# Next graph's scores moved into the unit before, exponential ahead of ScalarE's other work, scores ordered by row-half pairs, and the last root on ScalarE

## The chip, the cores and the metric

The kernel runs as one program on the 8 cores of one Trainium2 chip. Each core works alone on its share of the graphs, and there is no traffic between cores. The metric is the device time in microseconds of the slowest core.

## The reference, cut to what matters

The input holds 64 graphs of 128 nodes with 512 features, and a 0/1 matrix per graph. Each core takes 8 graphs. For every graph the reference computes

```
h     = relu(layernorm(x))
edge  = norm1(attn(q(h),  k(h),     v(h),     mask = adj transposed) + h)
node  = norm2(h + attn(q2(h), ek(edge), ev(edge), mask = adj))
out   = x + norm3(node + w2 @ gelu(w1 @ node + b1) + b2)
```

with 8 heads of 64 features, softmax over masked scores, layer norms with a gain and a shift, an exact gelu, and 2048 inner features in the last stage. All is float32 in and out. Products with the weights are formed from operands split into a high and a low part, so each such product is three matmuls.

## The kernel before, in words

The 8 graphs of a core are two groups of 4. For each group two attention layers are computed (edge, then node), then both groups go through the feed-forward stage. A layer of a group is a *run*; there are four runs. In a run, the work on one graph is cut into two *units*: a unit is the four heads of one parity, that is, of one 64-row half of the feature tiles. A run has 8 units, numbered v = 0 to 7 in the code and 0 to 31 over all; units 2b and 2b + 1 belong to graph b.

The order of all work is written out once, as a list of steps (`attention_steps`, `ffn_steps`). Each engine walks the same list and does the steps that concern it, so the list sets the order on each engine's queue, and semaphores hold an engine until its operands are there. A unit goes through these steps:

- `scores` (TensorE, line 1046): for both units of a graph at once, eight matmuls over 64 rows. Unit parity 0 uses rows 0 to 63 and writes bank 0, parity 1 uses rows 64 to 127 and writes bank 1. The step is taken at even v. The first matmul of each parity waits on `s_masked` until VectorE has masked, and so read, what that bank held before: the unit of the same parity of the graph before.
- `shift` (VectorE): four maskings with a maximum (line 884, counted by `s_masked`), then the subtraction of the maximum (line 888).
- `exp` (ScalarE, line 751).
- `pt` (TensorE, line 1055): four transposes of the exponentials, and `pt_evac` (ScalarE, line 740), their copy. The steps of a unit's iteration take these two, and the next two, for the unit before.
- `half` (TensorE, line 1002): half a projection tile, six matmuls of 512 columns; this is filler work from a list, 1 to 3 halves per unit. `evac` copies a finished tile, on ScalarE (line 716) or VectorE (line 840).
- `av` (TensorE, line 1068): the values. `norm` (VectorE, lines 896 and 902): a reciprocal and a product. `add_h` (GpSimd, line 633): the residual.

At even v, ScalarE also normalises a finished row (`apply`, line 757) and recomputes h for the residual (`h_again`, line 746); both stand ahead of `exp` in its queue. In the last run, ScalarE and VectorE also split the feed-forward weights (`prep_hi`, `prep_lo`).

So the order of TensorE in the iteration of unit u is: scores of units u and u + 1 (if v is even), `pt` of u - 1, halves, `av` of u - 1. That of VectorE is: `shift` of u, some splits and copies, `norm` of u - 1.

The feed-forward stage ends with the second group's four graphs one after the other: last products (`late_down`, TensorE, line 1011), then on VectorE the residual (line 934), statistics and moments (lines 940, 947) and centring (line 955). The factor, 1 over the root of the variance, is made on GpSimd by a sum and a power (`moments`, lines 659 and 661). The graphs in `SHARED_OUTS`, the first two, are then scaled on ScalarE (line 791) and added on GpSimd (line 667), the last two are scaled and added on VectorE (line 963). SP stores each graph (line 579).

Of the kernel before, what the change touches and what calls it, by code (L numbers as in the profile page):

```python
# [26 lines left out]
ACT = mybir.ActivationFunctionType  # L27
# [3 lines left out]
P = 128  # L31
# [4 lines left out]
HU = H // 2  # L36
# [25 lines left out]
EARLY_UPS = 8  # L62
LATE_DOWNS = 4
LATE = GROUPS * FT - LATE_DOWNS
SHARED_OUTS = tuple((GROUPS - 1, b) for b in range(GB - 2))
WARM_UPS = 14
WARM_BETWEEN = 4
PREPS = 2 * FT
# [10 lines left out]
         + [("up", g, t) for g in range(GROUPS) for t in range(FT)])  # L79
TILE_NO = {tile: n for n, tile in enumerate(TILES)}  # L80

SCORE_ORDER = ((0, 0), (1, 0), (0, 1), (2, 0), (1, 1), (3, 0), (2, 1), (3, 1))
L0_HALVES = (2, 1, 2, 1, 2, 1, 2, 1)
L1_HALVES = (3, 2, 2, 2, 2, 2, 2, 3)
PREP_L1 = (0, 1, 2, 1, 2, 2, 0, 2)
# [4 lines left out]
def attention_steps(g):  # L90
# [22 lines left out]
    def finish(unit):  # L113
        out.extend([("pt", unit), ("pt_evac", unit)])
# [14 lines left out]
    for u in range(UNITS):  # L129
        layer, v = divmod(u, LAYER_UNITS)  # L130
        unit = g * UNITS + u
        run = 2 * g + layer
        if u == 0:
            tiles(L0_TILES)
        if u == LAYER_UNITS:
            if last:
                tiles([("up", t) for t in range(EARLY_UPS)], 0)
            else:
                tiles(FIRST_TILES, 1)
        if v % 2 == 0:  # L140
            out.append(("scores", unit))
        out.append(("shift", unit))
        if u == 6:
            out.append(("turned", "edge", g, 0))
        prep_lo()
        has_prev = v > 0 or (u == 0 and not first)
        if has_prev:
            finish(unit - 1)
        if v % 2 == 0:
            if v >= 4:  # L150
                out.append(("apply", run, v // 2 - 2))
            elif layer == 0 and not first:
                out.append(("apply", run - 1, v // 2 + 2))
        if v % 2 == 0:
            out.append(("h_again", run, v // 2))
        if first and u in (5, 7):
            out.append(("relu_x", (u - 5) // 2))
        out.append(("exp", unit))
        if v in (3, 5, 7):
            out.append(("ln_row", run, (v - 3) // 2))  # L160
        if u == 1 and not first:
            out.append(("ln_row", run - 1, 3))
        if (last and u == 2) or (first and u == LAYER_UNITS + 2):
            out.append(("mask", run + 1))
        if (first and u == LAYER_UNITS) or (last and u == 0):
            out.append(("load_adj", run + 1))
        if first and u in (2, 4):
            out.append(("ln_x", (u - 2) // 2))
        half(L0_HALVES[v] if layer == 0 else 2 if last else L1_HALVES[v])
        if last:  # L170
            prep(1 if layer == 0 else PREP_L1[v])
        if last and u == 7:
            out.append(("load_early",))
        if has_prev:
            values(unit - 1)
        if u == 0:
            out.append(("load_h", run, 1))
            if first:
                out.extend([("load_x", 0), ("load_x", 1)])
        if v >= 2 and v % 2 == 0:  # L180
            if v // 2 + 1 < GB:
                out.append(("load_h", run, v // 2 + 1))
            elif not (last and layer == 1):
                out.append(("load_h", run + 1, 0))
        if first and layer == 1 and v == 4:
            out.extend([("prep_load", 0), ("prep_load", 1)])
        if first and u == UNITS - 1:
            out.append(("keep_stats",))
        if layer == 0 and v in (5, 7):
            out.append(("turn", "edge", g, v // 2 - 2))  # L190
        if u == LAYER_UNITS - 1:

            tiles(BRIDGE_TILES)
            other = ("h", 1) if first else ("n2", 0)

            def load_x(b):
                if first:
                    out.append(("load_x", b))

            def next_x(step, b):  # L200
                if first:
                    out.append((step, b))

            out.append(("turned", "edge", g, 1))
            half(1)
            finish(unit)
            out.append(("apply", run, 2))
            half(2)
            values(unit)
            out.extend([("load_h", run + 1, 1), ("turn", "edge", g, 2), ("ln_row", run, 3), ("turned", "edge", g, 2)])  # L210
            if first:
                out.extend([("turn",) + other + (0,), ("turn",) + other + (1,)])
            load_x(2)
            load_x(3)
            prep_lo()
            half(2)
            out.append(("apply", run, 3))
            half(1)
            out.append(("turn", "edge", g, 3))
            if last:  # L220
                out.extend([("turn",) + other + (0,), ("turn",) + other + (1,)])
            out.append(("turned", "edge", g, 3))
            if last:
                prep(2)
            half(3)
            out.extend([("turned",) + other + (0,), ("turned",) + other + (1,)])
            prep_lo()
            next_x("ln_x", 2)
            next_x("ln_x", 3)
            half(2)  # L230
            next_x("relu_x", 2)
            next_x("relu_x", 3)
            if last:
                turn(*other, 2)
            half(2)
            if first:
                turn(*other, 2)
            if last:
                turn(*other, 3)
            half(2)  # L240
            if first:
                turn(*other, 3)
            else:
                prep(2)
            half(3)
# [15 lines left out]
def ffn_steps():  # L261
# [39 lines left out]
        if g == 1 and t == GB + 4:  # L301
            out.extend([("shift_x", 1, b) for b in range(GB)])
    for b in range(GB):
        out.extend([("late_down", b), ("add_res", 1, b), ("stats", 1, b), ("moments", 1, b)])
        if b:
            out.append(("out", 1, b - 1))
        out.append(("centre", 1, b))
    out.append(("out", 1, GB - 1))
    return out


# [22 lines left out]
def build(nc, x, adj_by_layer, w, cols, bias_rows, n2, w1, w2, ffn_cols, ffn_rows, out):  # L334
# [10 lines left out]
    with ctx:  # L345
# [13 lines left out]
        x_row = [sb(f"x_row{i}", [P, D]) for i in range(2)]  # L359
        ident = sb("ident", [P, P])  # L360
        val_v = sb("val_v", [P, GB, H, HV])
        neg_half = sb("neg_half", [P, 1])
        col, ffn_col, bias_up = sb("col", [P, 6, KT]), sb("ffn_col", [P, 2, KT]), sb("bias_up", [P, FT])
        peak, recip = sb("peak", [P, 2, HU]), sb("recip", [P, 2, HU])
        st_row, st_x = sb("st_row", [P, GB, 6]), sb("st_x", [P, GB, 6])
# [70 lines left out]


        s_const, s_ident0, s_ident, s_ones = sem("s_const"), sem("s_ident0"), sem("s_ident"), sem("s_ones")
        s_bias_ev = sem("s_bias_ev")
        s_first = [sem(f"s_first{k}") for k in range(KT)]  # L440
        s_stage = [sem(f"s_stage{i}") for i in range(3)]
        s_hi, s_lo = {who: sem(f"s_hi_{who}") for who in HI_BY}, {who: sem(f"s_lo_{who}") for who in LO_BY}
# [141 lines left out]
        def _(pool):  # L584
            nc.gpsimd.memset(ident[:, :], 0.0).then_inc(s_ident0, 1)
            nc.gpsimd.memset(neg_half[:, :], -0.5).then_inc(s_ident0, 1)
            pool.wait_ge(s_ident0, 2)
            nc.gpsimd.affine_select(out=ident[:, :], in_=ident[:, :], compare_op=ALU.not_equal, fill=1.0,
                                    base=0, pattern=[[-1, P]], channel_multiplier=1).then_inc(s_ident, 1)

# [27 lines left out]
            for step in steps:  # L618
# [27 lines left out]
                elif step[0] == "shift_x":  # L646
                    g, b = step[1:]
                    pool.wait_ge(s_res_in[b], g * 16 + 16)
                    nc.gpsimd.tensor_tensor(x_res[b], x_res[b], shift3[:, :], ALU.add).then_inc(s_xb, 1)
                elif step[0] == "moments":  # L650
                    g, b = step[1:]
                    n = g * GB + b
                    wait_alone(pool, s_mv_out, n + 1)
                    wait(pool, s_rstd_out, n)
                    if (g, b - 2) in SHARED_OUTS:
                        pool.wait_ge(s_scaled, b - 1)
                    else:
                        wait_alone(pool, s_out, n - 1)
                    nc.gpsimd.tensor_scalar(var_out[:, :], mv_out[:, b % 2, 1:2], LN_EPS, None, ALU.add).then_inc(s_var_out, 1)  # L659
                    pool.wait_ge(s_var_out, n + 1)  # L660
                    nc.gpsimd.tensor_tensor(rstd_out[:, b % 2:b % 2 + 1], var_out[:, :], neg_half[:, :],
                                            ALU.pow).then_inc(s_rstd_out, 1)
                elif step[0] == "out" and step[1:] in SHARED_OUTS:
                    g, b = step[1:]
                    pool.wait_ge(s_scaled, b + 1)
                    pool.wait_ge(s_xb, g * GB + b + 1)
                    nc.gpsimd.tensor_tensor(n_row[g][b], n_row[g][b], x_res[b], ALU.add).then_inc(s_out_shared, 1)  # L667

        @block.scalar
        def _(act):  # L670
# [66 lines left out]
            for step in steps:  # L737
# [36 lines left out]
                elif step[0] == "gelu":  # L774
# [6 lines left out]
                    else:  # L781
# [2 lines left out]
                        nc.scalar.activation(act_f(f), ps_tile[n % 2][:, :], ACT.Gelu,  # L784
                                             bias=bias_up[:, t:t + 1]).then_inc(s_gelu, 1)

                elif step[0] == "out" and step[1:] in SHARED_OUTS:
                    g, b = step[1:]
                    act.wait_ge(s_centred, g * GB + b + 1)
# [5 lines left out]
        def _(dve):  # L795
# [76 lines left out]
            for step in steps:  # L872
# [75 lines left out]
                elif step[0] == "centre":  # L948
# [4 lines left out]
                    if n == 0:  # L953
                        dve.wait_ge(s_rows, 16 * 5)
                    nc.vector.scalar_tensor_tensor(n_row[g][b], n_row[g][b], mv_out[:, b % 2, 0:1], gain3,
                                                   ALU.subtract, ALU.mult).then_inc(s_centred, 1)
                elif step[0] == "out" and step[1:] not in SHARED_OUTS:
                    g, b = step[1:]
                    n = g * GB + b
# [208 lines left out]
```

## Time and profile before

| | |
|---|---|
| median of 3 runs | 407.97 us (407.29 to 409.8) |
| the profiled execution, its own time | 407.63 us |
| its span on the slowest core | 405.9 us (all cores 403.9 to 405.9 us) |
| TensorE matmul busy | 391.9 us, 97% |
| VectorE, ScalarE, GpSimd busy | 234.2, 172.7, 105.4 us |
| share of TensorE in the chain that ended last | 85% |
| attention runs | about 40 to 250 us of the span, feed-forward after it |

Busy times overlap between engines and don't add up to the span. PE is TensorE's matmul, PEld its weight load, DVE is VectorE, ACT ScalarE, POOL GpSimd; SP issues the DMAs. L884 is line 884 of the kernel. A float32 matmul shows as two records, so the eight matmuls of a score step are 16. Where the profile says what an engine waited for, that stands in brackets, or behind the bar, as "idle before <- releaser".

### The profile page before, as it was taken

What the parts mean: (1) busy time and instruction counts of PE and PEld (TensorE: products, weight loads), DVE (VectorE), ACT (ScalarE), POOL (GpSimd) and SP (SyncE); (2) the same over time, 40 slices, a digit from 0 to 9 for tenths busy, and PEclk for the clock granted to TensorE, in tenths of its full rate; (3) what the DMA queues carried; (4) which work ended last, traced back from release to release, by engine and by line L of the source; (5) the groups of instructions that cost most, each with busy time, mean ns of one, the idle gap of its engine ahead of it and who ended that gap; (6) DMA issues with size and microseconds to landing.
All of it is one profiled execution on the core that took longest, in us unless ns stands there. A gap on an engine that the chain in (4) does not pass through costs nothing.

```text
span 405.9 us, 6058 instructions; the slowest of 8 cores (403.9 to 405.9 us)
## 1 busy us (share of the span) xinstructions
PE 391.9 (97%) x2132; PEld 329.1 (81%) x2132; DVE 234.2 (58%) x621; ACT 172.7 (43%) x306; POOL 105.4 (26%) x157
## 2 busy tenths in 40 slices
PE   8799999999999999999999999999999999999993
PEld 8588888878888888887888888788888888888882
DVE  4626767561455478965457765763892766322166
ACT  3548456635244557766635676532420111111110
POOL 4400043221023122221002322001980128900016
PEclk9999999999999999999999999999999999999998
DMA  7996001130003143462113423323300014100002
GB/s 197 249 250 237 2 27 28 30 101 0 2 26 98 58 105 105 84 181 51 53 52 78 112 74 78 106 76 130 105 0 0 27 52 94 38 0 2 0 0 103
DMA packets 18317, 30.55 MB, mean 75 GB/s; under 512 B 2032, under 2 KB 4080, under 8 KB 18288
## 3 DMA queue, kind: packets, MB, share of 16 engines
q1 hardware_dynamic: 18288, 30.18, 26.7%
q8 instruction: 17, 0.28, 0.3%
q14 instruction: 12, 0.10, 0.1%
HBM read 27.03 MB, written 3.15 MB: 74 GB/s over the span
## 4 chain that ended last, share of the span: by engine, by line
PE 85%; DMA 4%; POOL 3%; DVE 3%; ACT 2%; issue 1%; SPq 1%; POOLq 0%; DVEq 0%
PE bank L1002 50%; PE bank L1011 19%; PE bank L1068 6%; PE bank L1046 4%; PE bank L1055 4%; DMA proj_ek<-in_w_q 3%; PE bank L971 2%; DMA x_row<-in_ffn_w 1%; ACT row L757 1%; POOL w_q_lo L607 1%; POOL row L667 1%; POOL ln_row L596 1%; POOL var_out L659 0%; SPq L513 0%; ACT w_q_hi L702 0%
## 5 line engine op out<-in xcount | busy, mean ns | idle before, releaser
L633 POOL TENSOR_TENSOR row<-row,h_row 128x256 f32<-128x256 f32 x32 | 24.0, 749 | 135.1 <-DVE row L902 135.1
L784 ACT ACTIVATE proj_k<-bank,bias_up 128x512 f32<-128x512 f32 x24 | 16.6, 690 | 79.7 <-PE bank L1002 79.7
L1002 PE MATMUL bank<-hT_hi,w_q_hi 128*128 128x512 f32 x96 | 39.6, 413 | 1.8 <-DVE w_q_lo L823 1.5
L1002 PE MATMUL bank<-hT_hi,w_q_lo 128*128 128x512 f32 x96 | 37.7, 393 | 0.0
L1002 PE MATMUL bank<-hT_lo,w_q_hi 128*128 128x512 f32 x96 | 37.4, 390 | 0.0
L927 DVE CAST act_hi<-proj_k 128x512 fp32r<-128x512 f32 x24 | 15.0, 624 | 36.5 <-PE bank L1011 36.0
L740 ACT ACTIVATE probT<-bank 128x512 f32<-128x512 f32 x32 | 19.1, 597 | 31.5 <-PE bank L1055 31.2
L884 DVE CUSTOM_DVE_ANT_0 prob<-bank,mask 128x128 f32<-128x128 f32 x128 | 29.4, 286 | 4.3 <-PE bank L1046 4.3
L751 ACT ACTIVATE prob<-prob 128x512 f32<-128x512 f32 x32 | 20.0, 625 | 23.1 <-DVE prob L888 23.1
L896 DVE RECIPROCAL recip<-bank 128x4 f32<-128x4 f32 x32 | 5.6, 176 | 36.1 <-PE bank L1068 35.9
L888 DVE TENSOR_TENSOR prob<-prob,peak 128x512 f32<-128x512 f32 x32 | 23.6, 738 | 1.1
L659 POOL TENSOR_SCALAR var_out<-mv_out 128x1 f32<-128x1 f32 x8 | 5.1, 638 | 69.3 <-DVE mv_out L947 69.3
L1002 PEld LDWEIGHTS bank<-hT_hi,w_q_hi 128*128 128x128 f32 x96 | 18.1, 188 | 6.1 <-issue 1.9
L929 DVE TENSOR_TENSOR act_lo<-proj_k,act_hi 128x512 fp32r<-128x512 f32 x24 | 22.4, 935 | 0.8
L1002 PEld LDWEIGHTS bank<-hT_hi,w_q_lo 128*128 128x128 f32 x96 | 18.0, 188 | 4.1
L1055 PE MATMUL bank<-ident,prob 128*128 128x128 f32 x128 | 20.1, 280 | 0.9 <-ACT prob L751 0.9
L1002 PEld LDWEIGHTS bank<-hT_lo,w_q_hi 128*128 128x128 f32 x96 | 18.1, 189 | 3.1
L1002 PE MATMUL bank<-hT_hi,w_k_hi 128*128 128x512 f32 x48 | 19.4, 403 | 0.0
L1002 PE MATMUL bank<-hT_hi,w_k_lo 128*128 128x512 f32 x48 | 18.9, 393 | 0.0
L1002 PE MATMUL bank<-hT_lo,w_k_hi 128*128 128x512 f32 x48 | 18.7, 390 | 0.0
L1068 PEld LDWEIGHTS bank<-val_ev,probT 128*128 128x128 f32 x128 | 16.8, 191 | 1.3
L1068 PEld LDWEIGHTS bank<-val_v,probT 128*128 128x128 f32 x128 | 16.8, 191 | 1.3
(192 smaller groups left out, 1047.8 us busy)
## 6 DMA issues: line engine op xcount, KB each, us to landing
x_row<-in_ffn_w SPq DMA_DIRECT2D x32, 256.0 KB, 2.9
h_row<-in_x SPq DMA_DIRECT2D x18, 256.0 KB, 2.8
val_v<-in_x SPq DMA_DIRECT2D x8, 256.0 KB, 3.4
x_row<-in_x SPq DMA_DIRECT2D x6, 256.0 KB, 3.6
proj_q<-in_w_v SPq DMA_DIRECT2D x4, 256.0 KB, 6.8
proj_ek<-in_w_q SPq DMA_DIRECT2D x1, 1024.0 KB, 11.7
val_ev<-in_w_k SPq DMA_DIRECT2D x1, 1024.0 KB, 16.6
proj_q<-in_w_q SPq DMA_DIRECT2D x1, 1024.0 KB, 17.1
```

Source lines behind the costliest of these rows:

```text
L633: nc.gpsimd.tensor_tensor(dst, dst, parity_heads(h_row[b % 2][:, :], par), ALU.add).then_inc(s_add, 1)
L740: nc.scalar.activation(probT[:, :], ps_probT[:, :], ACT.Copy).then_inc(s_pt_evac, 1)
L751: nc.scalar.activation(prob[unit % 2][:, :], prob[unit % 2][:, :], ACT.Exp, scale=SCALE).then_inc(s_exp, 1)
L784: nc.scalar.activation(act_f(f), ps_tile[n % 2][:, :], ACT.Gelu, bias=bias_up[:, t:t + 1]).then_inc(s_gelu, 1)
L884: masked = nc.vector.tensor_tensor_reduce(dst[:, j, :], src[:, j, :], mask[layer][:, v // 2, :], 1.0, LOWEST, ALU.add, ALU.max, peak[:, un ...
L888: nc.vector.tensor_tensor(dst, dst, peak[:, unit % 2, :].unsqueeze(2).broadcast_to([P, HU, P]), ALU.subtract).then_inc(s_shift, 1)
L929: nc.vector.tensor_tensor(lo, act_f(f), hi.bitcast(F32), ALU.subtract).then_inc(s_act, 1)
L1002: last = nc.tensor.matmul(ps_tile[n % 2][:, :], lhsT, rhs, start=(k == 0 and i == 0), stop=(k == KT - 1 and i == 2))
L1011: mm = nc.tensor.matmul(ps_down[b][:, :], a[:, b * P:(b + 1) * P], c[t], start=(start and i == 0), stop=(stop and i == 2))
L1046: mm = nc.tensor.matmul(ps_scores[par][:, j * P:(j + 1) * P], q[half, j, b * P:(b + 1) * P], k[half, j, b * P:(b + 1) * P], start=True, st ...
L1055: last = nc.tensor.transpose(ps_probT[:, j * P:(j + 1) * P], prob[unit % 2][:, j * P:(j + 1) * P], ident[:, :])
L1068: last = nc.tensor.matmul(ps_av[par][:, j * HV:(j + 1) * HV], probT[:, j * P:(j + 1) * P], (val_ev if layer else val_v)[:, b, 2 * j + par, ...
```

## The change

Four edits, all in the order of steps but the last.

- In the iterations v = 1, 3, 5, the scores of the coming graph (units u + 1 and u + 2) are now taken behind `pt` of the unit before and ahead of the halves; the step at v = 2, 4, 6 is gone. The code of the step itself, its waits among it, is the same. At v = 0 the scores stay where they were.
- `exp` now comes right behind `pt_evac` where v is above 0, ahead of `apply`, `h_again` and `relu_x`. At v = 0 it stands behind `h_again`, as before.
- The eight score matmuls are ordered (0, 0), (0, 1), (1, 0), (1, 1), ..., so that the two row halves alternate all the way.
- For the second group's four graphs the factor is now made by a root on ScalarE (with the constant `eps` as its bias) and a reciprocal on VectorE, in a new step `invert` behind `centre`. The third graph joins `SHARED_OUTS`. Each graph's `out` comes right behind its `invert`.

```diff
-SHARED_OUTS = tuple((GROUPS - 1, b) for b in range(GB - 2))
+SHARED_OUTS = tuple((GROUPS - 1, b) for b in range(GB - 1))
...
-SCORE_ORDER = ((0, 0), (1, 0), (0, 1), (2, 0), (1, 1), (3, 0), (2, 1), (3, 1))
+SCORE_ORDER = tuple((j, par) for j in range(HU) for par in range(2))
...
-        if v % 2 == 0:
+        if v == 0:
             out.append(("scores", unit))
         out.append(("shift", unit))
...
         if has_prev:
             finish(unit - 1)
+        if v:
+            out.append(("exp", unit))
         if v % 2 == 0:
             if v >= 4:
                 out.append(("apply", run, v // 2 - 2))
...
         if v % 2 == 0:
             out.append(("h_again", run, v // 2))
+        if v == 0:
+            out.append(("exp", unit))
         if first and u in (5, 7):
             out.append(("relu_x", (u - 5) // 2))
-        out.append(("exp", unit))
...
+        if v in (1, 3, 5):
+            out.append(("scores", unit + 1))
         half(L0_HALVES[v] if layer == 0 else 2 if last else L1_HALVES[v])
...
     for b in range(GB):
-        out.extend([("late_down", b), ("add_res", 1, b), ("stats", 1, b), ("moments", 1, b)])
-        if b:
-            out.append(("out", 1, b - 1))
-        out.append(("centre", 1, b))
-    out.append(("out", 1, GB - 1))
+        out.extend([("late_down", b), ("add_res", 1, b), ("stats", 1, b), ("moments", 1, b), ("centre", 1, b),
+                    ("invert", 1, b), ("out", 1, b)])
...
-            pool.wait_ge(s_ident0, 2)
+            nc.gpsimd.memset(eps[:, :], LN_EPS).then_inc(s_ident0, 1)
+            pool.wait_ge(s_ident0, 3)
...
-                elif step[0] == "moments":
+                elif step[0] == "moments" and step[1] == 0:
...
+                elif step[0] == "moments" and step[1] == 1:
+
+                    n = GB + step[2]
+                    act.wait_ge(s_mv_out, n + 1)
+                    if step[2] == 0:
+                        act.wait_ge(s_ident, 1)
+                    act.wait_ge(s_rstd_out, n - 1)
+                    nc.scalar.activation(std_out[:, n % 2:n % 2 + 1], mv_out[:, n % 2, 1:2], ACT.Sqrt,
+                                         bias=eps[:, :]).then_inc(s_std_out, 1)
...
+                elif step[0] == "invert":
+
+                    g, b = step[1:]
+                    dve.wait_ge(s_std_out, b + 1)
+                    if b >= 2:
+                        dve.wait_ge(s_scaled, b - 1)
+                    nc.vector.reciprocal(rstd_out[:, b % 2:b % 2 + 1], std_out[:, b % 2:b % 2 + 1]).then_inc(s_rstd_out, 1)
```

## Rows read from the trace of the kernel before

**Rows 1.** The page, parts 1 and 5: busy time and the costliest groups of instructions.
```profile
PE 391.9 (97%) x2132; PEld 329.1 (81%) x2132; DVE 234.2 (58%) x621; ACT 172.7 (43%) x306; POOL 105.4 (26%) x157
...
L896 DVE RECIPROCAL recip<-bank 128x4 f32<-128x4 f32 x32 | 5.6, 176 | 36.1 <-PE bank L1068 35.9
...
L1055 PE MATMUL bank<-ident,prob 128*128 128x128 f32 x128 | 20.1, 280 | 0.9 <-ACT prob L751 0.9
```

**Rows 2.** Chain of waits, merged: start us, us, engine, tile, line, count.
```profile
103.08 4.33 PE bank L1002 x18
...
125.46 0.84 PE bank L1068 x8
126.30 0.44 PE bank L1055 x4
...
130.35 1.19 PE bank L1046 x16
131.55 0.58 PE bank L1055 x4
...
136.19 4.12 PE bank L1002 x18
```

**Rows 3.** TensorE's timeline, transposes of unit 12 and scores of unit 14.
```profile
126.14 0.60 PE L1055 MATMUL bank<-ident,prob 128*128 128x128 f32 x4
...
130.28 1.26 PE L1046 MATMUL bank<-proj_ek,proj_q 64*128 64x128 f32 x16
```

**Rows 4.** VectorE's timeline, normalising unit 11, last masking read of unit 13.
```profile
126.34 0.18 DVE L896 RECIPROCAL recip<-bank 128x4 f32<-128x4 f32 x1 [2.65 <-PE bank L1068]
...
127.74 0.08 DVE L884 DVE_READ_ACCUMULATOR2_ANT peak<- 128x1 f32 x1
```

**Rows 5.** Transposes and maskings at units 1, 9, 25, 29: durations, first and last start.
```profile
L1055 PE MATMUL bank<-ident,prob x4: 272/272/273, 45.0 to 45.3; 128*128 128x128 f32 x4
L884 DVE DVE_READ_ACCUMULATOR2_ANT peak<- x4: 83/84/85, 46.0 to 46.6; 128x1 f32 x4
...
L1055 PE MATMUL bank<-ident,prob x4: 270/272/272, 107.2 to 107.6; 128*128 128x128 f32 x4
L884 DVE DVE_READ_ACCUMULATOR2_ANT peak<- x4: 82/82/83, 106.9 to 107.5; 128x1 f32 x4
...
L1055 PE MATMUL bank<-ident,prob x4: 270/272/273, 207.8 to 208.2; 128*128 128x128 f32 x4
L884 DVE DVE_READ_ACCUMULATOR2_ANT peak<- x4: 82/83/83, 208.0 to 208.6; 128x1 f32 x4
...
L1055 PE MATMUL bank<-ident,prob x4: 272/273/328, 227.5 to 227.9; 128*128 128x128 f32 x4
L884 DVE DVE_READ_ACCUMULATOR2_ANT peak<- x4: 83/84/85, 227.7 to 228.3; 128x1 f32 x4
```

**Rows 6.** Timelines around unit 20: ScalarE's copy, VectorE's subtraction.
```profile
159.07 0.60 ACT L740 ACTIVATE probT<-bank 128x512 f32<-128x512 f32 x1 [1.05 <-PE bank L1055]
...
160.39 0.69 DVE L888 TENSOR_TENSOR prob<-prob,peak 128x512 f32<-128x512 f32 x1
```

**Rows 7.** Timelines: ScalarE's second table load, its last Gelu, the first last-group moments.
```profile
244.94 1.28 ACT L780 ACT_TABLE_LOAD   x1
246.23 0.63 ACT L780 ACTIVATE proj_k<-proj_k 128x512 f32<-128x512 f32 x1
...
387.76 0.69 ACT L784 ACTIVATE proj_k<-bank,bias_up 128x512 f32<-128x512 f32 x1 [2.03 <-PE bank L1002]
...
392.31 0.18 DVE L947 BATCH_NORM_AGGREGATE mv_out<-st_out 128x2 f32<-128x6 f32 x1 [0.20 <-DVE st_out L940]
```

**Rows 8.** Timelines of the end: GpSimd's last addition, VectorE's last moments and scaling.
```profile
399.44 1.26 POOL L667 TENSOR_TENSOR row<-row,val_v 128x512 f32<-128x512 f32 x1
...
400.48 0.18 DVE L947 BATCH_NORM_AGGREGATE mv_out<-st_out 128x2 f32<-128x6 f32 x1 [0.20 <-DVE st_out L940]
...
402.55 0.75 DVE L963 SCALAR_TENSOR_TENSOR row<-row,rstd_out,val_v 128x512 f32<-128x512 f32 x1 [0.52 <-DVE row L955]
```

More of the change, by code:

```diff
@@ L361, in build @@
         val_v = sb("val_v", [P, GB, H, HV])
-        neg_half = sb("neg_half", [P, 1])
+        neg_half, eps, std_out = sb("neg_half", [P, 1]), sb("eps", [P, 1]), sb("std_out", [P, 2])
         col, ffn_col, bias_up = sb("col", [P, 6, KT]), sb("ffn_col", [P, 2, KT]), sb("bias_up", [P, FT])
@@ L438, in build @@
         s_const, s_ident0, s_ident, s_ones = sem("s_const"), sem("s_ident0"), sem("s_ident"), sem("s_ones")
-        s_bias_ev = sem("s_bias_ev")
+        s_bias_ev, s_std_out = sem("s_bias_ev"), sem("s_std_out")
         s_first = [sem(f"s_first{k}") for k in range(KT)]
@@ L654, in _ @@
                     wait(pool, s_rstd_out, n)
[L655 to L658, printed above, removed]
+                    wait_alone(pool, s_out, n - 1)
                     nc.gpsimd.tensor_scalar(var_out[:, :], mv_out[:, b % 2, 1:2], LN_EPS, None, ALU.add).then_inc(s_var_out, 1)
```

## The prediction

> **What bounds the kernel now.** I read the page first. TensorE is busy for 391.9 of 405.9 us [rows 1], so what counts is what TensorE does, and every moment in which it has nothing to do. Next I took the chain of waits, merged, in the middle of an attention stage [rows 2]: what is to be seen there is that TensorE's pieces follow each other without a gap, one unit after another: transposes 0.44 us, tiles, values 0.84 us, and once per graph the scores, 1.19 us. Then I put the timelines of TensorE and VectorE side by side at the same place [rows 3, 4]. VectorE is not late there: its reciprocal sits idle until TensorE's values are done, 2.65 us in this row, and 35.9 us over all 32 units [rows 1, 4]. So VectorE runs in lockstep behind TensorE, and whatever TensorE is made to wait for on VectorE costs TensorE time at once. That is the point on which the change turns.
>
> **What the moved scores wait for.** One score step writes two banks, one for the first unit of the coming graph and one for the second. Its second bank is still held by the second unit of the graph before, until VectorE has masked that unit's scores (`s_masked`). Today the step comes a whole unit later, when the masking is long past. In the changed order TensorE comes to it straight behind the first unit's transposes. On VectorE, however, the masking of the second unit stands behind `norm` of the unit before the first, and this starts when TensorE has finished those values, just ahead of the same transposes.
>
> The clock times of one such place, the units 11 to 13: TensorE ends the values at 126.30 [rows 2], runs the transposes of unit 12 and ends them at 126.14 + 0.60 = 126.74 [rows 3]. The scores would start 0.07 us before that end, as they do behind the values (130.28 against 130.35 [rows 2, 3]), so at 126.67. VectorE starts its reciprocal at 126.34 and ends the last of the four maskings at 127.74 + 0.08 = 127.82 [rows 4]. TensorE hears of it some 0.05 us later (VectorE's reciprocal took 0.04 us to follow TensorE [rows 2, 4]). The wait is 127.87 - 126.67 = **1.20 us**.
>
> There are 12 such places (v = 1, 3, 5 in four runs). In eight of them (all v = 3 and 5 but the last run's v = 5, and v = 1 of the third run) the distance from the last transpose to the masks is this one to a tenth: 8 x 1.20 = 9.6 us. The other four I read singly, from the last start of the transposes plus 0.20 (0.27 of the matmul, less 0.07) and the last accumulator read plus 0.13 [rows 5]: unit 1, 46.6 + 0.13 against 45.3 + 0.20, 1.23 us (VectorE copies a value tile first); unit 9, 107.63 against 107.8, nothing; unit 25, 208.73 against 208.4, 0.33 us; unit 29, 228.43 against 228.1, 0.33 us. Sum of the waits: 9.6 + 1.23 + 0.66 = **+11.5 us**.
>
> How much of a step stands behind the wait is not shown by the trace. If the first bank's matmuls ran on during it, what is left is eight passes of 0.11 us (the rate of four transposes in 0.44 us [rows 2]), 0.88 instead of 1.19 us: the place costs 1.20 - 0.31 = 0.9 us. If the wait breaks up the pairing of the halves, 16 passes of 0.11 us follow it, 1.76 us, and the place costs 1.8 us. I take 1.20, since by the new order the other half of the very first pair is what waits, and nearly all stands behind it.
>
> Queued behind the waiting matmul are the tiles of that unit, then its values; for these ScalarE's copy of the transposed weights, VectorE's `norm` and GpSimd's addition wait. All of them are idle today and simply come later, so the cost is not multiplied. Nor does the wait shrink by itself: its start and its end both follow from the same values of TensorE.
>
> **Scores by row-half pairs.** All 16 steps get the new order. Sixteen passes of 0.27 us lie in 1.26 us [rows 3], so the two halves overlap already. Eight passes a half need 7 x 0.11 = 0.77 us from first start to last, and 0.1 more for a first pass of a switched array, 0.87; measured are 1.26 - 0.27 = 0.99. I take -0.1 us a step, **-1.6 us**; the bounds are 0 and 1.19 - 0.88 = 0.31 us (-4.9).
>
> **What stands behind a score step** changes: tiles in place of transposes. Transposes behind scores take 0.58 instead of 0.44 us, and three half tiles behind scores 4.33 instead of 4.12 us [rows 2]. So the switch costs 0.21 instead of 0.14 us, for 12 steps **+0.8 us**, between 0 and +2.5.
>
> **Exponential ahead.** TensorE waits for an exponential 0.9 us in the whole program [rows 1], in the last run, where ScalarE does other work first. That wait goes, but what follows it is the place at unit 29, whose wait ends when VectorE does and not sooner: most comes back there. I take **-0.3 us** (0 to -0.9). In the graphs where VectorE is late, ScalarE will now sit idle: at unit 20 it ends its copy at 159.67 and the exponential can't start before VectorE's subtraction ends at 161.08 [rows 6]. 1.4 us later are then the normalised row, the activated input, the evacuation of a tile and the copy of the next transposes. What hides this is TensorE's own new wait of 1.20 us ahead of the values that need that copy; without that cover it could cost up to 1.4 us at each of three units.
>
> **The end.** The last graph's factor goes from GpSimd (a sum, then a power) to a root on ScalarE and a reciprocal on VectorE. Now the last scaling waits for that power and starts at 402.55 [rows 8]. After: the moments start at 400.48 [rows 8]; centring follows when they are done, 0.18 us and 0.04 to hear of it, so from 400.70 to 401.45 (it takes 0.75 us, as the last scaling does), because the third graph's scaling no longer stands between them. The root lies beside the centring; the trace shows none, but even the 0.63 us of a wide activation [rows 7] fits beside 0.75. The reciprocal takes 0.18 us [rows 1], the scaling starts 0.1 us behind it, at 401.7 instead of 402.55: **-0.9 us**. Its DMA is issued and lands that much sooner. The third graph now ends in ScalarE's scaling and an addition of 1.26 us on GpSimd; the second graph's starts at 399.44 today behind GpSimd's share of the factors [rows 8], and as this goes, the third's can end near 401. VectorE has one reciprocal more per graph, and room for it: the moments come every (400.48 - 392.31) / 3 = 2.72 us [rows 7, 8], the pace of TensorE.
>
> The root needs another function table. In this trace a table load takes 1.28 us, and the activation behind it starts as it ends (244.94 + 1.28, 246.23 [rows 7]). ScalarE's last Gelu ends at 387.76 + 0.69 = 388.45, the first moments at 392.31 + 0.18 = 392.49 [rows 7]: 4.0 us, so the load is free if it is issued behind the Gelu. The Trainium skill (ScalarE: Activation LUTs, What ACT_TABLE_LOAD costs) adds a drain of about 1.38 us to it, 2.66 us for a switch. No drain is seen in these rows, and both would fit into the 4.0 us; only with the load held behind the moments would the Trainium skill's 2.66 us make the end 1.0 us later instead of 0.9 earlier.
>
> The third constant (one more GpSimd memset) is covered by the wait for the first weights. Removed from GpSimd are eight small instructions, moved past its queue nothing; SP issues the same DMAs in the same order, no step that loads is moved.
>
> **Sum.** 11.5 - 1.6 + 0.8 - 0.3 - 0.9 = +9.5 us. The profiled execution took 407.63 us (its span of 405.9 and 1.7 around it): 417.1. The median of the runs is 0.34 above it, so **417.4 us**.
>
> **Rivals.**
> - *Not slower.* VectorE has the second unit masked before the first unit's transposes end, as it has at unit 9 [rows 5], and TensorE never waits; what is left are the gains, -2.0 us: 405.9 us. For it speaks only that unit 9 shows the case; against it the order of VectorE's steps (the masks stand behind the values) and eight equal distances. It decides if no more than one place of the twelve waits for 1.2 us. 8%.
> - *The first bank runs ahead* during the wait, 0.9 us a place instead of 1.20 at nine places: -2.7 us, 414.7 us. For it speaks that the two halves overlap as they do [rows 3]. 12%.
> - *ScalarE blocks.* The late copies at the three units around unit 20 come through to TensorE: +4.2 us, 421.6 us. Against it the cover above. 5%.
> - *The root's table load is exposed* behind the first moments: 392.49 + 0.05 + 1.28 = 393.8, and the root behind it, against 393.3, when VectorE has centred and wants it. At most 0.8 us of the 0.9 is lost, if it is kept to the last graph: 418.2 us. 5%.
>
> **Numbers.** The forecast has 70%. Its own range, by the prices of the waits (0.9 to 1.8), the pairing and the switch, is 414.5 to 420.5. With the first bank running ahead the range is **413.5 to 420.5**, and leaves out the not slower case, the blocked ScalarE and the edges. About 1% (4 us) is what a measurement can tell from no change. Faster by over 1%: only if the pairing gains twice its price as well, 2%; within 1%: the rest of the first rival and a small part of the others, 8%; slower by over 1%: 90%.
>
> **What would show it.** In the profile after: in idle times before TensorE's score line VectorE's masking as releaser, about 11 us in 10 or 11 times, longest 1.2 to 1.3 us; the idle of VectorE before the masks (`prob <- bank`) gone; the score step without a wait 0.1 us shorter; TensorE's busy time hardly changed, but spread over a longer span; the last scaling some 1.2 us behind the last moments instead of 2.07; the table load between the last Gelu and the first root. If TensorE shows no idle time at its score line, the argument is wrong from its second part on.

## The result and the profile after

The changed kernel takes 419.89 us (median of three runs, 419.61 to 420.36; 420.12 with a fourth of 471.34), the kernel before 408.88 us (four runs): a ratio of 1.0287, 95% interval 1.026 to 1.0315, or +11.7 us. A run now and then, of any kernel, is some per cent longer, with the cores of one die at a lower granted clock (0.82 to 0.87 in the fourth run), and the ratios and times here and below leave such runs out. Forecast were 417.4 us and +9.5 us. The sign, the wait and its place came as forecast. 3.2 us of the loss belong to a term that the sum did not have; the terms that it had come to some 1 us less than forecast, which is about what the runs can tell.

The page of the changed kernel, slowest core, parts 1 and 5:

```profile
PE 398.6 (95%) x2132; PEld 329.8 (79%) x2132; DVE 234.5 (56%) x624; ACT 175.3 (42%) x312; POOL 101.7 (24%) x151
...
L905 DVE RECIPROCAL recip<-bank 128x4 f32<-128x4 f32 x32 | 5.8, 180 | 49.0 <-PE bank L1084 48.6
L893 DVE CUSTOM_DVE_ANT_0 prob<-bank,mask 128x128 f32<-128x128 f32 x128 | 29.3, 284 | 1.2 <-PE bank L1062 1.2
...
L1071 PE MATMUL bank<-ident,prob 128*128 128x128 f32 x128 | 19.4, 274 | 0.0
```

Against [rows 1] these things move. VectorE is idle 49.0 instead of 36.1 us ahead of its reciprocal, though the change gives it no less to do: it waits for a TensorE that is itself held up. Ahead of its masks 1.2 us of idle time are left of 4.3; the forecast had them gone. The transposes wait for no exponential any more (0.0 instead of 0.9). And TensorE is busy 6.7 us longer with the same 2132 matmuls, which the forecast had not expected.

The wait one unit pair ahead of the place that the prediction worked through, at the scores behind unit 10's transposes (at the prediction's own place, behind unit 12's, the step takes 2.08 us, the same within 0.01): TensorE's timeline, then VectorE's, on core 0 (start us, us, engine, line, operation, tile, count, and in brackets the idle time before it and its releaser):

```profile
118.95 0.60 PE L1071 MATMUL bank<-ident,prob 128*128 128x128 f32 x4
119.48 0.49 PE L1062 MATMUL bank<-proj_ek,proj_q 64*128 64x128 f32 x2
120.69 1.16 PE L1062 MATMUL bank<-proj_ek,proj_q 64*128 64x128 f32 x14 [0.72 <-DVE peak L893]
121.78 0.50 PE L1018 MATMUL bank<-hT_hi,w_q_hi 128*128 128x512 f32 x1
```

```profile
119.15 0.18 DVE L905 RECIPROCAL recip<-bank 128x4 f32<-128x4 f32 x1 [1.42 <-PE bank L1084]
119.37 0.42 DVE L911 TENSOR_TENSOR row<-bank,recip 128x256 f32<-128x256 f32 x1
119.71 0.28 DVE L893 CUSTOM_DVE_ANT_0 prob<-bank,mask 128x128 f32<-128x128 f32 x1
...
120.55 0.08 DVE L893 DVE_READ_ACCUMULATOR2_ANT peak<- 128x1 f32 x1
```

The order is the one that the prediction gave for its place: reciprocal, `norm`, four masks, then the scores go on, 0.06 us after the last mask's read ends at 120.63. Two passes slip in at 119.48, ahead of the wait, so the profile shows only 0.72 us of idle time. The whole cost shows in the step's length. From the first start to the last it takes 2.09 us here and 0.89 us where it doesn't wait: 1.20 us, as forecast. TensorE's waits on core 0 (us in total, times, longest):

```profile
PE bank L1062 <- DVE peak L893: 7.2, 10, 0.8
```

Ten times was right; 11 us in all and a longest of 1.2 to 1.3 us were not, since 0.48 us of each place are booked as busy time of those two passes: 10 x 0.48 = 4.8 us, less 16 x 0.1 for the shorter steps, is 3.2 of the 6.7 us by which the busy time rose. Most of the rest lies in the feed-forward stage, as the experiments show.

The end, slowest core, timelines of ScalarE and of VectorE:

```profile
400.23 0.69 ACT L784 ACTIVATE proj_k<-bank,bias_up 128x512 f32<-128x512 f32 x1 [2.11 <-PE bank L1018]
400.94 1.28 ACT L794 ACT_TABLE_LOAD   x1
405.01 0.29 ACT L794 ACTIVATE std_out<-mv_out,eps 128x1 f32<-128x1 f32 x1 [2.79 <-DVE mv_out L956]
```

```profile
404.79 0.18 DVE L956 BATCH_NORM_AGGREGATE mv_out<-st_out 128x2 f32<-128x6 f32 x1 [0.20 <-DVE st_out L949]
...
413.15 0.18 DVE L956 BATCH_NORM_AGGREGATE mv_out<-st_out 128x2 f32<-128x6 f32 x1 [0.20 <-DVE st_out L949]
413.37 0.78 DVE L964 SCALAR_TENSOR_TENSOR row<-row,mv_out,x_row 128x512 f32<-128x512 f32 x1
414.07 0.15 DVE L972 RECIPROCAL rstd_out<-std_out 128x1 f32<-128x1 f32 x1
414.32 0.75 DVE L979 SCALAR_TENSOR_TENSOR row<-row,rstd_out,val_v 128x512 f32<-128x512 f32 x1
```

The last scaling starts 1.17 us behind the last moments instead of 2.07 [rows 8], and the table load lies behind the last Gelu, free. One number in this fence was the clue to the missing term: the first and the fourth moments are 8.36 us apart, 2.79 us a graph, where the kernel before had 2.72 [rows 7, 8]. The last graphs come at TensorE's pace, and the change has nothing there for TensorE to do.

### The profile page after: what moved, and what is told of

It reads as the page before. It is cut to its first block and busy times, and to the rows that moved or that the text cites. A ratio compares the mean times of both kernels' runs of the same rounds, so it can differ in the third digit from the quotient of the medians.

```text
span 417.6 us, 6060 instructions; the slowest of 8 cores (416.2 to 417.6 us)
## 1 busy us (share of the span) xinstructions
PE 398.6 (95%) x2132; PEld 329.8 (79%) x2132; DVE 234.5 (56%) x624; ACT 175.3 (42%) x312; POOL 101.7 (24%) x151
## 5 line engine op out<-in xcount | busy, mean ns | idle before, releaser
L936 DVE CAST act_hi<-proj_k 128x512 fp32r<-128x512 f32 x24 | 16.4, 685 | 37.1 <-PE bank L1027 36.5
L897 DVE TENSOR_TENSOR prob<-prob,peak 128x512 f32<-128x512 f32 x32 | 22.1, 692 | 1.1
L757 ACT ACTIVATE row<-row,ln_row 128x512 f32<-128x512 f32 x16 | 13.0, 810 | 8.8 <-POOL ln_row L601 8.8
```

The lines of the kernel that those rows point to most:

```text
L757: nc.scalar.activation(row[b][:, :], row[b][:, :], ACT.Identity, bias=ln_row[:, b, 1:2], scale=ln_row[:, b, 0:1]).then_inc(s_apply, 1)
L897: nc.vector.tensor_tensor(dst, dst, peak[:, unit % 2, :].unsqueeze(2).broadcast_to([P, HU, P]), ALU.subtract).then_inc(s_shift, 1)
L936: nc.vector.tensor_copy(hi, act_f(f)).then_inc(s_act_hi, 1)
```

## The experiments

Times of several rounds come with their interval against the kernel before on the same chip. "The attention stage" is the time from the first scores to the end of the last unit's values, median of the cores; "the last 500" is the time from the first to the last start of TensorE's last 500 matmuls. In the kernel before these are 205.2 and 112.6 us, in the changed one 215.0 and 115.2.

**The kernel before again, another chip.**

> The kernel of before, unchanged, for its trace on this chip. In the trace of the changed kernel the matmuls of the feed-forward stage follow each other at 0.233 us, in that of before at 0.227 us, on all cores, though the change touches none of them; over that stage this is some 3 us that the prediction did not have. Theory A, it comes with the change (new small tensors in SBUF, another program): here 0.227 us. Theory B, it belongs to the execution or the chip: here either pace, and then the same pace in the other kernels of this call.

408.7 us, attention 204.7, last 500 112.6 us. The next two runs, on the same chip, take 112.6 and 115.2 us for the last 500: the slower pace comes from the kernel, not from the chip or the execution.

**The moved scores alone**, on the kernel before.

```diff
-        if v % 2 == 0:
+        if v == 0:
             out.append(("scores", unit))
...
+        if v in (1, 3, 5):
+            out.append(("scores", unit + 1))
         half(...)
```

> The kernel before with the moved scores alone: the step at v = 2, 4, 6 goes to v = 1, 3, 5 ahead of the halves; old order of the matmuls, old place of the exponential, old end. Theory waits: TensorE waits for the masks at 10 to 11 places of up to 1.2 us, so 11 to 12 us slower than before, feed-forward stage unchanged. Rival, the first bank runs ahead during the wait: 8.5 to 9.5 us slower. Rival, the waits are not what costs (the cost lies in the exponential or the end): within 2 us of before.

420.12 us, ratio 1.0275 (1.0252 to 1.0299): +11.2 us, all in the attention stage (216.0). The rivals in which the waits are not what costs (within 2 us of before) and in which the first bank runs ahead (8.5 to 9.5 us) are gone. That this part alone costs nearly what the whole change costs is chance: the rest of the change has a loss and gains that nearly cancel, as the next runs show.

**The changed kernel with the scores back in their old place.**

```diff
-        if v == 0:
+        if v % 2 == 0:
             out.append(("scores", unit))
...
-        if v in (1, 3, 5):
-            out.append(("scores", unit + 1))
```

> The changed kernel with the scores put back to v = 0, 2, 4, 6; pairs, exponential ahead and the new end stay. Theory waits: all of the loss goes and the small gains are left, pairs 1.6, exponential 0.9 and end 0.9, so 2 to 3.5 us faster than before (0.992 to 0.995). Theory A on the pace of the feed-forward stage (it comes with the new tensors): 3 us of that are eaten, so equal to before, and 0.233 us a matmul in the stage. Theory B: the pace of the kernel before on this chip.

408.67 us, ratio 0.9986 (0.9966 to 1.0005). The attention stage falls to 202.6 us, 2.6 below the kernel before, and yet the time is that of before: the last 500 take 115.2 us. The rest of the change holds a loss of its own.

**The second unit's masks ahead of `norm`**, in the changed kernel, at nine of the places that wait.

```diff
-        out.append(("shift", unit))
+        if v not in (3, 5) and not (v == 1 and u == 1 and not first):
+            out.append(("shift", unit))
...
+        if v in (2, 4) or (u == 0 and not first):
+            out.append(("shift", unit + 1))
```

> The changed kernel, in which VectorE masks the second unit of a graph (shift) ahead of the normalising of the unit before (norm), at nine of the eleven places that wait; the scores stay moved. Theory waits: VectorE idles there now, so the masks are done before the transposes end and the nine waits of 1.2 us go: about 10.5 us faster than the changed kernel, 1 us either side of before. Rival, the cost is the place of the scores itself (the switch of the array, the order of TensorE's work): it stays, at least 8 us slower than before. Rival, the late normalising now holds the values: half of the gain is lost.

411.26 us, ratio 1.0051 (1.0032 to 1.007). Only VectorE's order differs from the changed kernel's, and 9.6 us are gone (1.0051 against 1.0287); TensorE's waits at the score line shrink from ten to one (releaser: us in total, times):

```profile
  DVE peak L896: 0.8, 1
```

So it is VectorE's order that the moved scores run into, and not the move by itself.

**The two small tensors alone**, unused, in the kernel before.

```diff
-        neg_half = sb("neg_half", [P, 1])
+        neg_half, eps, std_out = sb("neg_half", [P, 1]), sb("eps", [P, 1]), sb("std_out", [P, 2])
```

> The kernel before with two unused small tensors, where the changed kernel has eps and std_out; every later tensor moves by 64 or 128 bytes, no instruction is added. The moved scores alone left the feed-forward stage at 0.227 us a matmul, the kernels with the new end had 0.233 on all cores. Theory layout: the moved operands cost it, so 0.233 us here and about 3 us slower than before. Theory program: the added instructions (or the functions of the new end) do it, so 0.227 us here and no difference.

412.09 us, ratio 1.0089 (1.0058 to 1.0121), +3.6 us; attention unchanged (204.9), last 500 115.2 us. No instruction differs. What differs is where the tensors behind them lie: the small ones move by 64 bytes a partition, those aligned to 128 bytes (`LINE`) by 128.

**Scores back, the small tensors packed** into one behind the last small one, so that nothing else moves.

```diff
-        neg_half, eps, std_out = sb("neg_half", [P, 1]), sb("eps", [P, 1]), sb("std_out", [P, 2])
+        neg_half = sb("neg_half", [P, 1])
...
+        root = sb("root", [P, 3])
+        eps, std_out = root[:, 0:1], root[:, 1:3]
```

> The changed kernel with the scores put back, as before, and eps and std_out packed into a gap between two tensors, so that every other tensor lies where it lay in the kernel before. Theory layout: 0.227 us a matmul again, 3 us less than with the tensors in between, so 3 to 4 us faster than before (0.990 to 0.993). Theory program: 0.233 us a matmul, equal to before.

405.70 us, ratio 0.9913 (0.9898 to 0.9928), last 500 112.6 us: the rest of the change gains 3.6 us once the tensors stay in place, and this beats the kernel before.

**The row-half pairs alone**, in the kernel before.

```diff
-SCORE_ORDER = ((0, 0), (1, 0), (0, 1), (2, 0), (1, 1), (3, 0), (2, 1), (3, 1))
+SCORE_ORDER = tuple((j, par) for j in range(HU) for par in range(2))
```

> The kernel before with the new order of the eight score matmuls alone. By the prediction 0.1 us for each of 16 steps: 1.6 us faster (0.996); if the overlap of the halves was complete already, no difference; if the pairs gain their upper bound, 4.9 us faster.

408.02 us, ratio 0.9968 (0.9951 to 0.9984): -1.3 us, 0.99 to 0.89 us a step.

**Packed, with the moved scores behind the unit's tiles** instead of ahead of them.

```diff
+        half(L0_HALVES[v] if layer == 0 else 2 if last else L1_HALVES[v])
         if v in (1, 3, 5):
             out.append(("scores", unit + 1))
-        half(L0_HALVES[v] if layer == 0 else 2 if last else L1_HALVES[v])
```

> The changed kernel with the moved scores one step later, behind the halves of the same unit and ahead of its values, and the new tensors packed as above. Theory waits: the half tiles take 1.4 us or more, so the masks are done when TensorE comes to the scores, and no wait is left but at the first units of a run: within 1.5 us of the kernel with the scores put back and packed. Rival, the cost is that the scores come early at all: 5 us or more slower than that one.

405.24 us, ratio 0.9915 (0.9884 to 0.9947). TensorE never waits at its score line, since its tiles give VectorE time to mask. The gain over the scores in their old place (405.70, ratio 0.9913) is within what these runs can tell. No version that ran has a lower median.

**The whole change, packed** in the same way.

> The whole change, with the two added small tensors packed into one behind the last small tensor (rstd_out), so that no other tensor moves. My theory: the layout is a cost by itself, and what is left is the forecast's own sum with the wait as the run of the moved scores alone measured it: +10.8 for the scores, -1.3 for the pairs, -0.9 for the end, so about 8.5 us over before, ratio 1.021 (1.017 to 1.025), and the last 500 matmuls stand 0.2266 us apart again (112.6 us from first to last). Rival (the slower feed-forward comes from the new end or from the steps that the change reorders there, not from addresses): 0.231 us apart (115.2 us), ratio 1.0287.

417.13 us, ratio 1.0207 (1.0179 to 1.0234), last 500 112.6 us, attention 215.0. Only the place of two small tensors, and so of those behind them, differs from the changed kernel: its own steps cost +8.5 us (7.3 to 9.6), that place the other 3.2.

**Which of the moved tensors counts**: one unused tensor in the kernel before, in three places, 128 bytes a partition.

```diff
+        pad = sb("pad", [P, 32], F32, ctx, LINE)
         act_hi = [...]        # here, or ahead of w2_end, or ahead of nT_b
```

> The kernel before with one unused tensor of 128 bytes a partition ahead of act_hi, after the attention tensors: only act_hi, act_lo, w2_end, nT_b and shift3 move, by 128 bytes; small tensors and attention tensors stay. Theory (the place of the feed-forward's large operands sets the pace): the last 500 matmuls take 115.2 us, the time rises by about 3 us to 411.7. Rival (the small tensors' 64 bytes, which ScalarE's and VectorE's operands include, do it): 112.6 us, time as before (408.7).

> The kernel before with the same unused tensor ahead of w2_end: w2_end, nT_b and shift3 move by 128 bytes, act_hi and act_lo stay. If the streamed operands' own place counts: 115.2 us for the last 500 matmuls. If the place of what ScalarE and VectorE write meanwhile (act_hi, act_lo) counts: 112.6. If their distance from the streamed operands counts: something between, or 115.2.

> The kernel before with the same unused tensor ahead of nT_b alone: nT_b and shift3 move. In the second group of graphs every up matmul streams nT_b (12 of 24 matmuls of a unit). If the streamed operand's own place counts, about the up matmuls' share of the loss shows, half of 2.6 us or more (113.9 us or above for the last 500); if not, 112.6.

411.53, 411.08 and 410.02 us; the last 500 take 115.2, 114.5 and 114.0 us (one trace each, its eight cores within 0.06 us of each other). The chain of waits, merged (start us, us, engine, tile, line, count; twelve matmuls a step), of the kernel before run again (L1002 is the up line, L1011 the down line), of the one with `nT_b` alone moved, and of the one with `act`, `w2_end` and `nT_b` moved (L1003 up, L1012 down):

```profile
336.80 2.72 PE bank L1011 x12
...
339.52 2.72 PE bank L1002 x12
```

```profile
339.84 2.79 PE bank L1003 x12
342.63 2.73 PE bank L1012 x12
345.36 2.79 PE bank L1003 x12
```

```profile
309.95 2.76 PE bank L1012 x12
...
343.40 2.80 PE bank L1012 x12
346.20 2.80 PE bank L1003 x12
```

The kernel before needs 2.72 us in both kinds of step. With `nT_b` moved, the up steps that stream it take 2.79 us and the down steps between them, which have nothing moved, 2.73. With `act` moved too, the down steps take 2.80 us though the second weights that they stream (`w_ek`, `w_ev`) stay where they were: a moved stationary operand does the same as a moved streamed one. So a matmul gets slower when one of its operands is moved and the other is not.

**A tensor of 256 bytes in the first of those places, and one of 128 ahead of everything.**

```diff
+        pad = sb("pad", [P, 64], F32, ctx, LINE)   # ahead of act_hi
...
+        pad = sb("pad", [P, 32], F32, ctx, LINE)   # ahead of w_hi, the first tensor
```

> The kernel before with an unused tensor of 256 bytes a partition, not 128, ahead of act_hi. Theory (a matmul is slow where its two operands, stationary and streamed, start at addresses that differ by an odd number of 128 bytes): the last 500 matmuls take 112.6 us again, time as before (408.6). Rival (any move away from the old places costs, or one of 512 bytes is needed): 115.2 us, 411.7.

> The kernel before with the unused tensor of 128 bytes ahead of the very first tensor, so that every tensor moves by 128 bytes and no two stand differently to each other. Theory (how the two operands stand to each other counts): 112.6 us for the last 500 matmuls, time as before (408.6). Rival (the operand's own address counts): 115.2 us or more, and 411.7 or more, since the weights move too.

408.51 and 408.56 us, both with 112.6 us for the last 500. The same stretch of the chain, 256 bytes first:

```profile
339.19 2.72 PE bank L1003 x12
341.91 2.72 PE bank L1012 x12
```

```profile
339.37 2.72 PE bank L1003 x12
342.09 2.72 PE bank L1012 x12
```

Every operand has a new address in the last kernel, and none is slow: not an address decides, but how operands stand to each other. A shift of 128 bytes between them costs, one of 256 does not.

**The exponential alone**, in the kernel before.

```diff
+        if v:
+            out.append(("exp", unit))
         if v % 2 == 0:
...
+        if v == 0:
+            out.append(("exp", unit))
...
-        out.append(("exp", unit))
```

> The kernel before with the exponential ahead of ScalarE's other work alone (the old order of the scores and of the row halves, the old end, no new tensors). The forecast's step: -0.3 us, ratio 0.999. Rival (what is left over when the pairs' -1.3 and the end's -0.9 are taken from the -3.6 of the change without its moved scores): -1.4 us, ratio 0.9966. The last 500 matmuls take 112.6 us either way.

408.6 us, ratio 1.0005 (0.9968 to 1.0041), attention 204.8. The interval holds the forecast's -0.3; the rival's -1.4 lies just outside, and the stage speaks against it too. TensorE waits for no exponential any more, but for ScalarE's copy ahead of the values, where the kernel before has no such wait (core 0; the line is read as those of the page):

```profile
L1071 PE MATMUL bank<-val_v,probT 128*128 128x65 f32 x128 | 16.2, 269 | 0.3 <-ACT probT L743 0.3
```

It is at the values of unit 18, on every core (0.3 to 1.1 us in one or two times). ScalarE's exponential, now at the head of its queue, waits 1.42 us there for VectorE's subtraction, and the copy comes that much later. One wait has taken the place of the other.

## Why the prediction was right, and where it failed

**The waits.** Price and place were right, the list was not quite. On core 0 nine places take 2.08 or 2.09 us against 0.89 (1.19 to 1.20 each), unit 1 takes 2.14 (1.25 against 1.23), unit 25 1.35 (0.46 against 0.33), unit 9 nothing, as forecast. Unit 29 was read as 0.33 us, from a trace in which its transposes still waited for the exponential [rows 5], and costs 1.20: where that wait is gone, the other comes in full. The forecast had named this under "Exponential ahead", but left its 0.33 in the sum. It does not take the new place of the exponential: with the moved scores alone the step there is as long (2.08 us), since TensorE, late by the waits ahead of it, finds the exponential done. That makes 9 x 1.20 + 1.25 + 0.46 = 12.5 us where 11.5 were forecast.

**What stands behind a score step** was forecast at +0.8 us, bounds 0 and +2.5. It came out at +0.7 us: added up from start to start in the two packed kernels (median of the cores), the transposes, the first two matmuls of each tile and the distances from one kind of step to the next take that much more with the moved scores. And yet, with packed tensors, the moved scores cost only 215.0 - 203.1 = 11.9 us of the attention stage, 0.6 less than the waits alone. The difference is in the other kernel: with the scores in their old place and the exponential ahead, TensorE waits for ScalarE's copy ahead of unit 18's values, 0.4 us of idle time on every core, and on some a second time at unit 29. From start to start that costs 0.8 to 1.1 us on the median core. With the moved scores no core shows such a wait.

**Pairs.** Forecast -0.1 us a step, measured 0.99 to 0.89; -1.6 us against -1.3 (-2.0 to -0.65).

**Exponential ahead.** -0.3 us forecast, +0.2 measured with an interval of 1.5 us to either side. The wait went, as forecast; alone, the edit brings the wait for the copy instead.

**The end.** -0.9 us forecast; on the slowest core 6.55 us from the last matmul's start to the last record instead of 7.42, -0.87.

**The sum of the forecast's own steps** was +9.5 us; the packed kernel measures +8.5 us, with 9.5 at the edge of its interval. In its trace the attention stage grows by 9.8 us instead of 11.5 - 1.6 + 0.8 - 0.3 = 10.4, and the end falls by 0.7. Its waits are 1.0 longer than forecast; what makes up for that is the wait for the exponential, which went with 0.6 to 1.0 us from start to start (median core, the two traces of the kernel before) and not with 0.3, and small differences in the pace of the tiles. That these nearly cancel is luck.

**The step that failed.** Of what the change adds the prediction priced only the memset of the "third constant", as covered; to the place that the new tensors take it gave no term, without a reason, and it took the feed-forward stage as untouched ("the pace of TensorE", 2.72 us a graph, was carried over). The trace could not show that price. But the diff shows two allocations ahead of operands of TensorE, and a sum that goes term by term should have held one for them, with a bound on either side. It measures +3.2 us between the changed kernel and the packed one, +3.6 (2.4 to 5.0) for the tensors alone; from the end of the last values to the last matmul's start the trace has 155.8 us with them and 152.6 without. The forecast's total missed by 2.2 us of gain or loss (+11.7 against +9.5): 3.2 missing, less 1.0 that its own steps had too much, of which the trace shows about half.

**The rivals.** *Not slower* fell with the moved scores alone. *First bank runs ahead* fell at the places: two passes slip in, but a place costs 1.20, not 0.9 us. *ScalarE blocks* fell for this kernel: TensorE waits for no copy in it. But its mechanism is there, and the cover that the prediction named is what hides it, as the wait at unit 18 shows in the kernels without the new waits. *Root's table load exposed* fell: ScalarE's Gelu ends at 400.92, the load starts at 400.94, takes 1.28 us, and the first root waits for VectorE's moments until 405.01. The Trainium skill (ScalarE: Activation LUTs, What ACT_TABLE_LOAD costs) puts a drain of about 1.38 us beside the load of about 1.28. The load agrees, and a drain shows neither between the Gelu and the load here nor in [rows 7].

**What stays open.** The chip's reason for the slower matmuls was not measured, only which tensors and shifts bring them. The two reads of TensorE, the streamed operand and the weights of the next matmul, getting in each other's way would fit; no run separated them. One place is not as plain: in the kernel with `act`, `w2_end` and `nT_b` moved, the steps that stream a moved `w2_end` past a moved `act` take 2.76 us (at 309.95), between the two levels, while the same pair at the same addresses takes 2.72 where everything is moved. The matmul starts show that such a step, behind a slow one, begins slow, up to 0.236 us apart, and is back at 0.226 to 0.227 us from its eighth matmul to the one before its last; between steps that stream `hT`, with nothing moved, the same kind of step takes 2.73 us (from 304.27 on core 0). Why the slowness lasts into the next step is open too.

## What to carry to other kernels

When a step that writes a shared bank is moved, ask what the bank's last reader stands behind on its own engine. If that is work which waits for the moving engine's piece just before, the wait can have the same length at place after place, as the 1.20 us here at nine of twelve; a few tiles in between, or the reader moved up, took it away here. And a new tensor is a change to all that are allocated behind it: put small ones at the end or into padding, and look at the pace of the matmuls in a stage that the change does not touch.

## What the hardware showed that was not expected

A shift of 128 bytes a partition between the two operands of a 512-column matmul raises a step of twelve from 2.72 to 2.80 us, about 7 ns a matmul, at a granted clock of 1.00 in either; 256 bytes cost nothing. The Trainium skill (SBUF — State Buffer, SBUF: two separate sides) says that TensorE's access never waits on anyone, and gives TensorE a second, independent read port for its weights (A bandwidth-pool intuition that's wrong). By that one would expect no cost from where the operands lie. The measurement decides: with no instruction changed, the place of the operands alone cost +3.6 us of 409 in the kernel with two unused tensors.
